# P V of two batches in one group, gamma's factor on GpSimd, one power for o, t and u, and x1 as a ScalarE activation

## What was changed

- `attend` makes P V of two batches as one group of 32 matmuls into the whole of `oy_bank`; `o_high_part`, `o_low_part` and `o_whole` move two batches at once.
- `o_factor` (1 + gamma * rstd) goes from ScalarE to GpSimd.
- o's moments of batches 1 to 57 are written beside those of t and u of other batches, so that one power serves all three.
- x1 = t * rstd + shift is a ScalarE activation; VectorE makes the shift -mean * rstd, one number per row.
- All engines' orders are written anew. Stages behind the projection run a batch later; the scores' heads go in the order 1, 3, 2, 0.

```diff
-    XR, PR, VR, BR, SR, OR = 4, 4, 8, 8, 8, 4
+    XR, PR, VR, BR, SR, MR, OR = 4, 4, 8, 6, 8, 16, 4
...
-        tu_mv, tu_rstd = sb("tu_mv", [128, 8, 2, 2]), sb("tu_rstd", [128, 8, 2, 1])
+        tu_mv, tu_rstd = sb("tu_mv", [128, MR, 3, 2]), sb("tu_rstd", [128, MR, 3, 1])
...
             def tu_power(b):
...
+                if b + 1 < ALONE:
+                    pool.wait_ge(o_moments, b + 2)
-                nc.gpsimd.tensor_tensor(tu_rstd[:, b % 8, :, 0], tu_mv[:, b % 8, :, 1], minus_half[:],
+                nc.gpsimd.tensor_tensor(tu_rstd[:, b % MR, :, 0], tu_mv[:, b % MR, :, 1], minus_half[:],
                                         ALU.pow).then_inc(tu_rstd_made, 1)
...
+            def o_factor(b):
+                if b == 0:
+                    pool.wait_ge(gamma_in, 16)
+                if 0 < b < ALONE:
+                    pool.wait_ge(tu_rstd_made, b)
+                    rstd = tu_rstd[:, (b - 1) % MR, 2]
+                else:
+                    pool.wait_ge(o_rstd_made, max(b - ALONE + 1, 0) + 1)
+                    rstd = o_rstd[:, b % SR]
+                nc.gpsimd.tensor_scalar(o_mult[:, b % PR], gamma_b[:], rstd, 1.0, ALU.mult, ALU.add).then_inc(o_mult_made, 1)
...
             def o_high_part(b):
-                act.wait_ge(pv_done, b + 1)
-                nc.scalar.activation(o_t_hi[:, b % PR], oy_bank[:, 0:D].rearrange("p (c n) -> p c n", c=KC),
-                                     ACT.Copy).then_inc(ot_hi_made, 1)
+                act.wait_ge(pv_done, b + 2)
+                nc.scalar.activation(o_t_hi[:, b % PR:b % PR + 2], oy_bank[:].rearrange("p (a c n) -> p a c n", a=2, c=KC),
+                                     ACT.Copy).then_inc(ot_hi_made, 2)
...
-            def o_factor(b):
-                if b == 0:
-                    act.wait_ge(gamma_in, 16)
-                act.wait_ge(o_rstd_made, b + 1)
-                nc.scalar.activation(o_mult[:, b % PR], gamma_b[:], ACT.Copy, bias=1.0, scale=o_rstd[:, b % SR]).then_inc(o_mult_made, 1)
...
+            def normalise_t(b):
+                act.wait_ge(t_shift_made, b + 1)
+                nc.scalar.activation(x1[:, b % SR], t_sb[:, b % SR], ACT.Identity, bias=t_shift[:, b % SR],
+                                     scale=tu_rstd[:, b % MR, 0]).then_inc(x1_made, 1)
...
             def o_low_part(b):
-                dve.wait_ge(ot_hi_made, b + 1)
-                low_part(o_t_lo[:, b % PR], oy_bank[:, 0:D].rearrange("p (c n) -> p c n", c=KC), o_t_hi[:, b % PR], ot_lo_made)
+                dve.wait_ge(ot_hi_made, b + 2)
+                nc.vector.tensor_tensor(o_t_lo[:, b % PR:b % PR + 2], oy_bank[:].rearrange("p (a c n) -> p a c n", a=2, c=KC),
+                                        o_t_hi[:, b % PR:b % PR + 2].bitcast(F32), ALU.subtract).then_inc(ot_lo_made, 2)
...
-            def normalise_t(b):
+            def shift_t(b):
                 dve.wait_ge(tu_rstd_made, b + 1)
-                nc.vector.tensor_scalar(x1[:, b % SR], t_sb[:, b % SR], tu_mv[:, b % 8, 0, 0:1], tu_rstd[:, b % 8, 0],
-                                        ALU.subtract, ALU.mult).then_inc(x1_made, 1)
+                nc.vector.scalar_tensor_tensor(t_shift[:, b % SR], tu_mv[:, b % MR, 0, 0:1], -1.0, tu_rstd[:, b % MR, 0],
+                                               ALU.mult, ALU.mult).then_inc(t_shift_made, 1)
...
             def attend(b):
-                pe.wait_ge(pt_made[0], b + 1)
-                pe.wait_ge(pt_made[1], b + 1)
-                pe.wait_ge(v_made, b + 1)
-                for c in range(KC):
+                pe.wait_ge(pt_made[0], b + 2)
+                pe.wait_ge(pt_made[1], b + 2)
+                pe.wait_ge(v_made, b + 2)
+                for a, c in itertools.product(range(2), range(KC)):
                     for j in range(HC):
                         first = 32 * (HC * c + j)
-                        last = nc.tensor.matmul(oy_bank[32 * j:32 * j + 32, c * N:c * N + N], v_sb[:, b % VR, first:first + 32],
-                                                probs_t[:, b % PR, j, c], start=True, stop=True)
-                last.then_inc(pv_done, 1)
+                        last = nc.tensor.matmul(oy_bank[32 * j:32 * j + 32, D * a + N * c:D * a + N * c + N],
+                                                v_sb[:, (b + a) % VR, first:first + 32],
+                                                probs_t[:, (b + a) % PR, j, c], start=True, stop=True)
+                last.then_inc(pv_done, 2)
```

More of the change, by code:

```diff
@@ L157, in _ @@
             load_x(3)
-            for t in range(-6, B + 9):
+            for t in range(-6, B + 11):
                 if t % 2 == 1 and XR <= (t + 2 * XR + 1) // 2 < PAIRS:
@@ L290, in _ @@
-                x_t_low(t // 2 + 2)
+                add_beta(t)
                 normalise_probs(0, t - 1)
             normalise_probs(1, 55)
+            bias_x1(50)
+            tu_power(51)
+            o_factor(52)
+            x_t_high(30)
+            normalise_probs(0, 56)
+            x_t_low(30)
+            normalise_probs(1, 56)
+            x_t_high(31)
+            tu_power(52)
+            o_factor(53)
+            normalise_probs(0, 57)
             bias_x1(51)
-            x_t_high(31)
@@ L494, in _ @@
-            o_high_part(2)
[L495 to L505, removed]
+            evict_probs(0, kq_bank, 3)
+            exps(2, 4)
+            exps(0, 5)
+            exps(1, 5)
+            evict_probs(1, v_bank, 3)
+            exps(3, 5)
@@ L516, in _ @@
                 evict_probs(0, kq_bank, t - 3)
+                evict_values(t + 1)
+                exps(3, t - 2)
+                y_high_part(t - 8)
+                normalise_t(t - 7)
+                evict_probs(1, v_bank, t - 3)
+                evict_k_or_q(t + 1)
+                y_high_part(t - 7)
+                exps(2, t - 1)
+                exps(1, t - 1)
                 exps(0, t - 1)
+                exps(3, t - 1)
+                evict_probs(0, kq_bank, t - 2)
                 o_high_part(t - 4)
-                exps(3, t - 2)
@@ new lines, in _ @@
+            exps(1, 58)
+            evict_probs(1, v_bank, 56)
+            evict_probs(0, kq_bank, 57)
+            y_high_part(52)
+            evict_values(61)
+            exps(3, 59)
+            normalise_t(53)
+            exps(1, 59)
+            exps(0, 59)
+            evict_k_or_q(61)
+            exps(2, 59)
+            y_high_part(53)
+            evict_probs(1, v_bank, 57)
+            evict_probs(0, kq_bank, 58)
+            normalise_u(49)
+            exps(2, 60)
+            o_high_part(56)
@@ new lines, in _ @@
+            evict_values(62)
+            exps(3, 60)
+            exps(0, 60)
+            exps(1, 60)
+            evict_k_or_q(62)
+            normalise_t(54)
+            evict_probs(1, v_bank, 58)
+            evict_probs(0, kq_bank, 59)
+            y_high_part(54)
+            exps(0, 61)
+            evict_values(63)
+            exps(2, 61)
+            exps(1, 61)
+            exps(3, 61)
+            normalise_t(55)
+            evict_k_or_q(63)
+            evict_probs(1, v_bank, 59)
@@ new lines, in _ @@
+            y_high_part(55)
+            o_whole(58)
+            exps(3, 62)
+            normalise_t(56)
+            exps(2, 62)
+            evict_probs(0, kq_bank, 60)
+            y_high_part(56)
+            evict_probs(1, v_bank, 60)
+            exps(1, 62)
+            normalise_t(57)
+            exps(0, 62)
+            evict_probs(0, kq_bank, 61)
+            y_high_part(57)
+            evict_probs(1, v_bank, 61)
+            exps(3, 63)
+            exps(2, 63)
+            o_whole(60)
@@ new lines, in _ @@
+            mask_and_min(2, 5)
+            add_bias(1)
+            o_statistics(1)
+            o_aggregate(1)
+            gnn_low_part()
+            shift_t(0)
+            o_low_part(2)
+            mask_and_min(0, 6)
+            scale_o(1)
+            for t in range(8, B - 6, 2):
+                mask_and_min(1, t - 2)
+                invert_sums(1, t - 3)
+                add_x(t - 7)
+                mask_and_min(3, t - 2)
+                mask_and_min(2, t - 2)
+                if t >= 9:
+                    u_statistics(t - 9)
+                t_statistics(t - 7)
+                add_bias(t - 6)
+                if t >= 9:
+                    u_aggregate(t - 9)
+                o_statistics(t - 6)
+                t_aggregate(t - 7)
+                o_aggregate(t - 6)
+                mask_and_min(2, t - 1)
+                mask_and_min(1, t - 1)
+                shift_t(t - 7)
+                y_low_part(t - 8)
+                invert_sums(0, t - 2)
+                scale_o(t - 6)
+                add_x(t - 6)
+                mask_and_min(0, t - 1)
+                y_low_part(t - 7)
+                add_x1(t - 8)
+                mask_and_min(3, t - 1)
+                u_statistics(t - 8)
+                t_statistics(t - 6)
+                u_aggregate(t - 8)
+                add_bias(t - 5)
@@ L901, in _ @@
```

(161 more changed lines are left out.)

864 lines of the change are left out of this document (340 added, 524 removed).

## The program it belongs to

```python
def _layernorm(x, axis=-1, eps=1e-05):
    m = jnp.mean(x, axis=axis, keepdims=True)
    v = jnp.var(x, axis=axis, keepdims=True)
    return (x - m) / jnp.sqrt(v + eps)

# _L0_gnn_ref
qkv = (x @ w_qkv).reshape(b, n, 3, H, hd).transpose(2, 0, 3, 1, 4)
q, k, v = (qkv[0], qkv[1], qkv[2])
attn = jnp.einsum('bhnd,bhmd->bhnm', q, k) * scale
attn = jnp.where(attn_mask[None, None] == 0, -jnp.inf, attn)
attn = jax.nn.softmax(attn, axis=-1)
o = jnp.einsum('bhnm,bhmd->bhnd', attn, v).transpose(0, 2, 1, 3).reshape(b, n, d)
o = o @ w_proj + b_proj
ln = (o - mu) * jax.lax.rsqrt(var + LN_EPS) * ln_gamma + ln_beta
return o + ln
# _L1_gnn_ref
y = jnp.einsum('nm,bmd->bnd', adj, x)
out = jnp.einsum('bnd,do->bno', y, weight) + bias
# reference
x = _layernorm(x + _L0_gnn_ref(x, ..., adj), axis=-1)
x = _layernorm(x + _L1_gnn_ref(x, adj, L1_gnn_weight, L1_gnn_bias), axis=-1)
```

## The kernel as it stood

| what | value |
|---|---|
| time, median of 3 | 426.78 us (426.32 to 427.0) |
| the profiled execution's time | 426.23 us |
| its span, first to last instruction | 424.4 us |
| TensorE matmuls busy | 411.3 us (97%) |
| TensorE weight loads busy | 378.9 us (89%) |
| ScalarE busy | 391.2 us (92%) |
| VectorE busy | 389.3 us (92%) |
| GpSimd busy | 360.7 us (85%) |
| granted TensorE clock, mean | 0.998 of full speed |
| power of o's variance, GpSimd L226 | x64, mean 613 ns |
| power of t's and u's variance, GpSimd L209 | x60, mean 711 ns |
| x1 on VectorE, L758 | x64, mean 442 ns |
| first eviction of o, ScalarE L402 | x58, mean 426 ns |
| second part of o, VectorE L655 | x58, mean 420 ns |

### Profiler output for the unedited kernel

One profiled execution on the slowest core, in us unless ns is written; L12 is line 12 of the kernel. 1 busy time (PEld: TensorE's weight loads), 2 busy tenths in 40 slices (PEclk: granted clock), 3 DMA queues, 4 the chain that ended last, 5 costly groups with the idle time before them and its releaser, 6 DMA issues.

```text
span 424.4 us, 14858 instructions
## 1 busy us (share of the span) xinstructions
PE 411.3 (97%) x4736; PEld 378.9 (89%) x4736; DVE 389.3 (92%) x2004; ACT 391.2 (92%) x1544; POOL 360.7 (85%) x461
## 2 busy tenths in 40 slices
PE   9999999999999999999999999999999999999784
PEld 8788999999999999999999999999999999898663
DVE  3898999999999999999999999999999999999985
ACT  4899999999999999999999999999999999989874
POOL 5778798888899888889988888988888897886975
PEclk9999999999999999999999999999999999999999
DMA  8801121122222112222211222221222110010012
GB/s 239 246 26 52 52 77 53 38 76 76 64 76 76 47 46 75 77 64 77 74 38 56 76 76 64 76 70 39 60 78 70 44 52 15 21 33 25 2 39 100
DMA packets 24829, 28.09 MB, mean 66 GB/s; under 512 B 2224, under 2 KB 20656, under 8 KB 24752
## 3 DMA queue, kind: packets, MB, share of 16 engines
q1 hardware_dynamic: 24752, 27.14, 21.6%
HBM read 18.74 MB, written 8.39 MB: 64 GB/s over the span
## 4 chain that ended last, share of the span: by engine, by line
PE 78%; ACT 8%; DVE 6%; POOL 4%; issue 3%; POOLq 0%; DVEq 0%; ACTq 0%
PE v_bank L1092 18%; PE kq_bank L1092 18%; PE w_bank L1092 9%; PE s_bank L1133 7%; PE oy_bank L1151 7%; PE kq_bank L1141 6%; PE v_bank L1141 5%; PE oy_bank L1167 5%; ACT probs L375 5%; DVE s_bank L707 1%; ACT probs_t L397 1%; PE w_bank L1085 1%; DVE x L758 1%; POOL x_bias L233 1%; POOL probs L187 1%
## 5 line engine op out<-in xcount | busy, mean ns | idle before, releaser
L375 ACT ACTIVATE probs<-s_bank,neg_max 128x128 f32<-128x128 f32 x512 | 187.7, 399 | 3.0 <-DVE neg_max L707 2.9
L187 POOL TENSOR_TENSOR probs<-probs,row_inv 128x512 f32<-128x512 f32 x128 | 134.4, 1051 | 3.8 <-DVE row_inv L715 3.6
L707 DVE CUSTOM_DVE_ANT_0 s_bank<-s_bank,block_add 128x128 f32<-128x128 f32 x512 | 135.0, 312 | 1.8 <-PE s_bank L1133 1.7
L375 ACT ACTIVATION_READ_ACCUMULATOR probs<-s_bank,neg_max 128x1 f32 x512 | 122.5, 239 | 0.0
L209 POOL TENSOR_TENSOR tu_rstd<-tu_mv,minus_half 128x2 f32<-128x2 f32 x60 | 42.7, 711 | 36.0 <-DVE tu_mv L754 34.1
L707 DVE DVE_READ_ACCUMULATOR2_ANT neg_max<- 128x1 f32 x512 | 72.5, 142 | 0.0
L1092 PE MATMUL kq_bank<-xt_hi,wqkv_hi 128*128 128x256 f32 x248 | 55.8, 306 | 0.5 <-ACT probs_t L397 0.3
L1092 PE MATMUL kq_bank<-xt_hi,wqkv_lo 128*128 128x256 f32 x248 | 49.7, 282 | 0.0
L1092 PE MATMUL kq_bank<-xt_lo,wqkv_hi 128*128 128x256 f32 x248 | 49.6, 281 | 0.0
L241 POOL TENSOR_TENSOR xb<-x_in,beta_b 128x256 f32<-128x256 f32 x64 | 46.9, 735 | 2.5 <-DMA x_in<-in_x 2.5
L226 POOL TENSOR_TENSOR o_rstd<-o_mv,minus_half 128x1 f32<-128x1 f32 x64 | 39.3, 613 | 9.9 <-DVE o_mv L737 9.8
(11 more groups left out here) (98 smaller groups left out, 1166.2 us busy)
## 6 DMA issues: line engine op xcount, KB each, us to landing
xt_in<-in_x_cols SPq DMA_DIRECT2D x32, 256.0 KB, 3.6
x_in<-in_x SPq DMA_DIRECT2D x32, 256.0 KB, 2.9
result<-out_sb SPq DMA_DIRECT2D x64, 128.0 KB, 2.4
wqkv<-in_L_gnn_w_qkv SPq DMA_DIRECT2D x3, 256.0 KB, 3.3
wproj<-in_L_gnn_w_proj SPq DMA_DIRECT2D x1, 256.0 KB, 5.0
wgnn<-in_L_gnn_weight SPq DMA_DIRECT2D x1, 256.0 KB, 8.0
b_proj_b<-in_L_gnn_b_proj SPq DMA_DIRECT2D x1, 128.0 KB, 5.6
beta_b<-in_L_gnn_ln_beta SPq DMA_DIRECT2D x1, 128.0 KB, 5.6
```

What stands on the lines that cost most here:

```text
L187: nc.gpsimd.tensor_tensor(p, p, row_inv[:, b % SR, 2 * i:2 * i + 2, :, None].to_broadcast([128, 2, KC, N]), ALU.mult).then_inc(normed[i], 1)
L375: last = nc.scalar.activation(probs[:, b % PR, j, c], s_bank[j][:, D * (b % 2) + N * c:D * (b % 2) + N * c + N], ACT.Exp, bias=neg_max[:, ...
L707: last = nc.vector.tensor_tensor_reduce(out=s, in0=s, in1=block_add[:], scale=-SCALE, scalar=HUGE, op0=ALU.add, op1=ALU.min, accum_out=neg ...
```

## Timing with the edit

Slower: a run takes 2.8% more time than it did.

The changed kernel takes 438.73 us, median of 4 runs (435.9 to 440.71), against 426.76 us before: 1.0278 times as long, interval 1.0251 to 1.0305. It is slower by 12.0 us. Its own runs spread by 1.1%, those before by 0.2%. The profiled execution was the slowest of the four, 440.71 us with a span of 438.9 us; differences read from it alone are up to 2 us too large.

A forecast was written before the change was run, and what follows sets the result against it. TensorE was taken to bound the repeating part, busy for all of a 12.44 us pair. 426.8 less 5.0 for the loop's 25 passes plus 1.0 for the drain gave about 422.8 us, range 419.5 to 427.0.

The forecast's parts named there:

- Two P V back to back save switches on TensorE: TensorE in the loop: one entry and exit saved, 0.19 us, aggregate order 0.09, one more switch 0.08; net 0.20 a pair.
- The other engines fit in the shorter pair: Loop: GpSimd at 11.5 us, ScalarE 11.8 and VectorE about 11, all within the forecast period of 12.24 us.
- The drain gets longer by an estimated 1 us: Drain: projection, aggregation and transform a batch later, and batches 62 and 63 getting P V together, add an estimated 1 us.
- The way to the other side: Loop: second aggregate or chain over w_bank holds TensorE 0.25 us a pair, losing 6 us, 429 us; slower by over 0.2%: 0.15.
- paired P V makes the drain long: Drain, a rival from the follow-up runs: with the last six batches single again, 426 us or below; no chance given.

## Review

### Why the prediction was wrong

It said 422.8 us, 4 us faster. The kernel took 438.7, slower by 12.0. The main cause lies in the rewritten orders, not in the operations: at the start GpSimd waits for a load ahead of work that was ready, worth 8.5 us (438.7 to 430.2 us with the two conversions of the fifth pair of x, its high and its low part, moved behind four normalisations of probabilities), and the stages from the projection on run a batch later, worth 6.8 us (426.4 to 433.2 us with this lag alone put into the kernel before). Set against them is a gain in the loop, as forecast in kind.

- *Two P V back to back save switches on TensorE, 0.20 us a pair, 5.0 us in 25 passes.* Right in size for the pairing and the new orders alone, with the three moved operations put back: the pair took 12.22 us instead of 12.43, and the 25 passes won 4.7 to 4.9 us. The changed kernel won less: 12.28 us a pair, and 2.2 us in 25 passes. That the switches are the reason rests on the gaps in the timelines and on this size; no run took a single switch out.
- *The other engines fit in the shorter pair.* GpSimd and VectorE: forecast 11.5 and about 11 us, measured 11.3 and 11.5. ScalarE was forecast to fall from 11.99 to 11.8 and rose to 12.18 of 12.28. Both halves of that step failed. Merging the eviction of o, one instruction of 605 ns for two of 426, left ScalarE at 11.96 to 11.98 us with the pairing alone. And the x1 activation does not have the size of the factor: 612 ns against 526. The Trainium skill ("VectorE: DVE Perf Modes", section "The TRN2 errata") has one price for a ScalarE instruction from SBUF to SBUF, 224 cycles and one per element, by its 1.2 GHz an estimate of 0.40 us for either. The trace does not agree: 526 and 612 ns, longer and unequal. With the moves undone the pair is 0.06 us shorter, and of two kernels with the start mended as above the one without the moves is 1.8 us faster (428.4 against 430.2). That a nearly full ScalarE is what holds TensorE back by these 0.06 us is argued: the trace shows no wait there.
- *The drain gets longer by an estimated 1 us.* This is the mis-sized term. The lag was seen, and put at 1 us with no working: everything from the projection on, one batch later, is work that TensorE and VectorE do at the end, and there nothing else fills the time. The lag alone lengthened the stretch from the last scores to the end from 31.3 to 38.3 us, with the period unchanged at 12.43. The changed kernel, start mended, fits this: from the end of its 25 passes to the end of the span it took 79.6 us, the kernel with the lag alone 79.2, the kernel before 71.9. The term could have been read from the orders: one batch more through a chain over the projection's bank, whose projections of the last six batches stood 4.4 to 5.7 us apart in the changed kernel, and 4.5 to 6.3 in the kernel before.
- *The start* does not stand in the prediction at all, and that omission is the largest single loss. The diff showed the fifth conversion of x moved ahead of the first normalisation, and the trace before showed that conversion wait for its load until 19.2 us. The arrival hardly changed, 19.8 us; what had to wait behind it did. GpSimd stood 8.3 us, TensorE 5.9, and the granted clock fell: 0.50 between 24 and 30 us and 0.83 between 20 and 40, against 1.00 with the order mended. Scores took 2.09 us behind the wait and 1.17 in the loop. The Trainium skill ("TensorE: Matmul & The Clock Gate", Part 1) has the array at 1.2 or 2.4 GHz by how busy it has been; the trace agrees: 0.50 behind the wait, 1.00 in the busy loop.
- *The way to the other side* was told as a wait for the second aggregate or for the projection bank, 0.25 us a pair in the loop, 429 us. The loop had no such wait; the side was right and the place wrong.
- *Rivals.* That paired P V makes the drain long was tried with the last six batches single again and the drain's orders rewritten for it: 432.2 us against 430.2, no gain. Twenty idle matmuls, whose result nobody reads, kept the clock up in the drain and brought 1.8 us by the medians, which is within the spread of the runs; at most about so much of the whole is the half-speed clock there.

The sum: 8.5 for the start, 6.8 for the lag, 1.8 for the moves, less 4.7 for the 25 passes with pairing and new orders alone, less 0.5 by which the start of that kernel, once mended, was ahead of the kernel before (its fourth group of scores began at 41.3 instead of 41.8 us): 11.9 us; measured 12.0. That it comes out so close is in part luck: most of these medians are uncertain by about 1 us, the terms come from different kernels, and the lag was priced in the kernel before, not in the changed one. The mended start brought 8.5 us with the moves and 6.7 without, a difference that is not clear of the noise. The clock's share of the drain is inside these numbers and is not added.

Three passes of the changed kernel's loop took 12.5 to 13.2 us, 1.4 us too long in all. The longest, 0.9 too long, comes from the moved operations, and the trace shows how (timelines of VectorE, GpSimd, ScalarE and TensorE):

```profile
234.31 1.05 DVE L778 SCALAR_TENSOR_TENSOR t_shift<-tu_mv,tu_rstd 128x1 f32<-128x1 f32 x1
234.30 1.04 POOL L189 TENSOR_TENSOR probs<-probs,row_inv 128x512 f32<-128x512 f32 x1
235.40 0.60 ACT L456 ACTIVATE x<-t_sb,t_shift,tu_rstd 128x256 f32<-128x256 f32 x1 [1.00 <-DVE t_shift L778]
237.05 0.66 PE L1160 MATMUL v_bank<-ident,probs 128*128 128x128 f32 x4 [0.71 <-ACT v_sb L417]
```

The shift of one number per row, 0.16 us elsewhere in the loop but for one of 0.39, took 1.05 us and ended with the GpSimd instruction beside it. ScalarE's x1 activation waited 1.00 us for it, the eviction of v behind that came late, and TensorE stood 0.71 us. The same chain stands in one pass of the kernel with the start mended and of the one with the idle matmuls, and in none with the moves undone.

Left open: the other two long passes, 0.2 and 0.3 us too long. A changed kernel with the lag taken out was not tried either: with P V in pairs at the end of a pass, the projection of the pair's first batch has to wait for the next pass.

### What to carry to other kernels

In a software pipeline the steady period is not the whole price: here a stage that moved one batch later cost nothing in the loop (12.43 us a pair with and without) and came due in the drain, once, with 6.8 us. An estimate for it is one more batch at the rate of the slowest chain there, so compare the distance from the first stage to the later ones in both orders and price it before the loop's gain. On an engine that works strictly in order, look at each wait for a load in the prologue and ask what ready work stands behind it; one item in the wrong place cost more here (8.5 us) than 25 passes won.

### What the runs showed of the hardware

- An idle stretch of TensorE cost twice. Behind 5.9 us of waiting up to 24 us, and 2.7 us up to 421 us, the granted clock was 0.50 for some microseconds (24 to 30 us, and 423 us to the end): a group of scores took 2.09 instead of 1.17 us, an unsplit product up to 2.05 instead of 1.1 us. With twenty idle matmuls in the second gap and the ones behind it, the clock was 1.00 and the unsplit products took 1.0 to 1.1 us to the last one. What that saves in time, 1.8 us by the medians, is not clear of the noise.
- A small VectorE instruction can be held for the length of a GpSimd one. In the changed kernel the shift of 128x1 with two operands from the SBUF took 0.13 to 0.16 us in 54 of 64 cases and 0.27 to 1.05 us in the other 10. Each of the 10 ran beside a GpSimd instruction on 128x256 or 128x512 and ended within 0.03 us of its end. Of the 54 short ones only one both began and ended within a GpSimd instruction, a power of one number a row. What the two engines contend for was not tested.
- On GpSimd a multiply and add of 128x256 by a per-row factor from one operand took 483 ns, the add of two operands of that size 739 ns. A power of three numbers a row took 868 ns, of two 711, of one 613 (about 550 in the drain): about 0.1 to 0.16 us for each further one, so one wide power is cheaper than two by some 0.45 us.
- The changed kernel's runs lay 4.8 us apart, those of the kernel before 0.7 to 1.3. With the start mended it was 1.3 us, with the drain's gaps filled 1.0; with the moves undone 3.2, and with the lag alone 2.9. In the changed kernel and in the one with the lag alone the slowest runs had the lowest mean clocks (0.974 at 440.7 us against 0.984 at 435.9; 0.987 at 434.4 against 0.999 at 431.6). What makes one run lose the clock and another not is open.
